# Moving side work between the slots of a selective-scan kernel: D, the FFN, delta's transposes and the normalising

### What is the reference?

```python
# u: [32, 1024, 512]; 16 states; rank 64
xn = layernorm(u)
delta_r, Bm, Cm = split(xn @ W_x.T, [64, 16, 16])
delta = softplus(delta_r @ W_dt.T + b_dt)
A_bar = exp(delta[..., None] * -exp(log_A))          # [b, l, d, n]
b_el  = delta[..., None] * Bm[:, :, None, :] * xn[..., None]
h[l]  = A_bar[l] * h[l-1] + b_el[l]                  # scan along l
y = einsum('bldn,bln->bld', h, Cm) + xn * D_param
xq, wq = fp8 rounding of xn and weight, each with the scale of its whole tensor
out = u + y + xq @ wq.T + bias
```

### What does the change do?

TensorE's D blocks move from slots 19, 23, 27, 31 to 38, 44, 49, 57. Each FFN block (four matmuls and the bias) is split into two halves of two matmuls, the bias with the second, at slots 20 to 47 in place of four whole blocks at 33, 36, 39, 42. BT and the four turns of delta come 12 and 16 slots sooner on TensorE; VectorE's four products duT come 15 slots sooner, BT on ScalarE 10, the four normalisations 4, so that each stands 13 slots behind its product in place of 2. VectorE's step of the fp8 rounding comes 2 slots later.

```diff
-         "BT": 37, "turn0": 46, "turn1": 49, "turn2": 52, "turn3": 55}
+         "BT": 25, "turn0": 30, "turn1": 33, "turn2": 36, "turn3": 39}
-D_AT = [19, 23, 27, 31]
-FFN_AT = [33, 36, 39, 42]
+D_AT = [38, 44, 49, 57]
+FFN_AT = [20, 26, 34, 35, 41, 42, 46, 47]
...
-          "BT": 40, "norm0": 50, "norm1": 53, "norm2": 56, "norm3": 59}
+          "BT": 30, "norm0": 46, "norm1": 49, "norm2": 52, "norm3": 55}
...
-DVE_AT = {"power0": 3, "power1": 5, "power2": 7, "power3": 8, "step": 14,
-          "turn0": 48, "turn1": 51, "turn2": 54, "turn3": 57}
+DVE_AT = {"power0": 3, "power1": 5, "power2": 7, "power3": 8, "step": 16,
+          "turn0": 33, "turn1": 36, "turn2": 39, "turn3": 42}
...
-            def add_ffn(K, q, i):
+            def add_ffn(K, q, i, half):
...
-                for c in range(NC):
+                for c in (2 * half, 2 * half + 1):
                     t.matmul(Y[i][:, :], xq[:, q, c, i * P:(i + 1) * P], wq[:, c], start=False, stop=False,
                              skip_group_check=True)
-                t.matmul(Y[i][:, :], one_r[:, 0:1].to_broadcast([2, P]), bias_r, start=False, stop=False,
-                         skip_group_check=True).then_inc(ffn_added, 1)
+                if half == 1:
+                    t.matmul(Y[i][:, :], one_r[:, 0:1].to_broadcast([2, P]), bias_r, start=False, stop=False,
+                             skip_group_check=True).then_inc(ffn_added, 1)
...
-                            add_ffn(K, q, FFN_AT.index(slot))
+                            add_ffn(K, q, *divmod(FFN_AT.index(slot), 2))
```

### What does the profiler show before the change?

The page is one execution under the profiler, slowest core; times in us unless marked ns, Lnnn a source line. Parts: engine busy times, 40 slices in busy tenths (PEclk is TensorE's granted clock), DMA queues, the critical chain, the costliest instruction groups (busy, mean ns, idle before and its releaser), DMA issues.

```text
span 1013.3 us, 17318 instructions; the slowest of 8 cores (1003.2 to 1013.3 us)
## 1 busy us (share of the span) xinstructions
PE 849.2 (84%) x6220; PEld 706.6 (70%) x6236; DVE 903.4 (89%) x893; ACT 909.7 (90%) x1720; POOL 699.2 (69%) x428
## 2 busy tenths in 40 slices
PE   3988988881589879988998898889879988997997
PEld 3878777770477767766776677677757766876875
DVE  2899999998788998899899889988998998899986
ACT  1898999998699899899989998999899899999982
POOL 0003000000699997997899899879998997999996
PEclk8697999995699999999999999999999999999999
DMA  8996999980013122311411221123113212111221
GB/s 256 329 312 227 296 337 345 343 285 18 14 39 93 44 47 81 95 49 41 133 42 42 94 85 47 48 84 85 43 52 110 71 42 82 47 42 52 95 57 58
DMA packets 40682, 118.13 MB, mean 117 GB/s; under 512 B 5043, under 2 KB 5043, under 8 KB 33430
## 3 DMA queue, kind: packets, MB, share of 16 engines
q1 hardware_dynamic: 40598, 117.04, 36.8%
HBM read 108.37 MB, written 8.65 MB: 115 GB/s over the span
## 4 chain that ended last, share of the span: by engine, by line
ACT 37%; DVE 29%; PE 23%; issue 5%; POOL 2%; SPq 1%; DMA 1%; DVEq 0%; POOLq 0%; ACTq 0%
ACT avals L538 16%; ACT bT L532 16%; DVE bT L824 11%; PE BP L1081 9%; DVE h L878 8%; PE Y L1040 5%; DVE bT L817 2%; POOL h L464 2%; DVE bT L819 2%; DVE bT L818 2%; ACT xn L493 2%; PE Y L1059 2%; PE M L953 2%; PE Y L1049 2%; PE M L966 1%
## 5 line engine op out<-in xcount | busy, mean ns | idle before, releaser
L464 POOL TENSOR_TENSOR h<-h,crep 128x1024 f32<-128x1024 f32 x256 | 603.3, 2370 | 31.7 <-DVE h L878 21.2
L1081 PE MATMUL BP<-ident,bT 128*128 128x128 f32 x2048 | 326.3, 283 | 72.0 <-DVE h L878 48.7
L532 ACT ACTIVATE bT<-duT,BT 128x512 f32<-128x512 f32 x512 | 360.3, 710 | 5.0 <-PE BP L1081 4.3
L538 ACT ACTIVATE avals<-delta,Aneg 128x512 f32<-128x512 f32 x512 | 358.0, 710 | 0.1
L1081 PEld LDWEIGHTS BP<-ident,bT 128*128 128x128 f32 x2048 | 231.0, 142 | 169.1 <-DVE h L878 101.9
L878 DVE TENSOR_TENSOR_SCAN h<-avals,state,BP 128x512 f32<-128x512 f32 x256 | 310.9, 1264 | 31.1 <-PE BP L1081 22.7
L878 DVE TENSOR_TENSOR_SCAN h<-avals,BP 128x512 f32<-128x512 f32 x256 | 298.1, 1206 | 45.1 <-PE BP L1081 40.4
L1040 PE MATMUL Y<-ident,h 128*128 128x128 f32 x2048 | 307.0, 274 | 2.1 <-POOL h L464 2.1
L1040 PEld LDWEIGHTS Y<-ident,h 128*128 128x128 f32 x2048 | 240.5, 141 | 2.8 <-POOL h L464 2.8
L462 POOL COPY state<-h 128x2 f32<-128x2 f32 x128 | 25.1, 196 | 193.1 <-DVE h L878 193.1
L1019 PEld LDWEIGHTS BP<-xt 128*128 128x128 f32 x426 | 57.2, 205 | 42.7 <-ACT xt L549 42.1
(11 more groups left out here) (165 smaller groups left out, 887.4 us busy)
## 6 DMA issues: line engine op xcount, KB each, us to landing
crep<-c_rows SPq DMA_DIRECT2D x128, 256.0 KB, 3.2
h<-in_L_attn_u SPq DMA_DIRECT2D x27, 1024.0 KB, 9.5
avals<-in_L_attn_u SPq DMA_DIRECT2D x26, 1024.0 KB, 9.8
duT<-in_L_attn_u SPq DMA_DIRECT2D x9, 1024.0 KB, 9.8
xt<-in_L_attn_u SPq DMA_DIRECT2D x8, 1024.0 KB, 7.9
out<-xt SPq DMA_DIRECT2D x8, 1024.0 KB, 6.1
delta<-in_L_ffn_weight SPq DMA_DIRECT2D x1, 1024.0 KB
c_rows<-dbl SPq DMA_DIRECT2D x8, 32.0 KB, 7.4
```

Of the source, the lines that this page charges most:

```text
L464: g.tensor_tensor(hn, hn, crep[:, step % NCREP].unsqueeze(1).to_broadcast([P, NC // 2, L]), ALU.mult).then_inc(prod_done, 1)
L532: ins = a.activation(bT[:, s % NB, i], duT[:, q, i], ACT.Copy, scale=BT[:, q, i, n:n + 1])
L538: a.activation(avals[:, (K * NS + n) % NA, c], delta[:, q, c], ACT.Exp, scale=Aneg[:, c, n:n + 1]).then_inc(a_ready, 1)
L1081: last = t.transpose(BP[unit % NBP][:, j * P:(j + 1) * P], bT[:, buffer, j, c * P:(c + 1) * P], ident[:, :])
```

### How long did it take before?

| what | value |
|---|---|
| time, median of 3 runs | 1013.29 us (1012.41 to 1015.01) |
| the profiled execution's own time | 1015.08 us |
| its span on the slowest core (cores 1003.2 to 1013.3 us) | 1013.3 us |
| busy: ScalarE, VectorE, TensorE, GpSimd | 909.7, 903.4, 849.2, 699.2 us |
| start of the first normalisation (L493) in two chunks after each other | 619.25 and 712.11 us: 92.9 us a chunk |
| VectorE scans L878, 256 from an initial state and 256 from zero | mean 1264 and 1206 ns |
| ScalarE decays L538 and B terms L532, 512 each | mean 710 ns each |
| chain that ended last, by engine | ACT 37%, DVE 29%, PE 23% |

### What was expected?

Three engines run almost in balance, ScalarE feeding the scans; its removed waits, 3.3 + 0.9 = 4.2 us a chunk, less 1 us returning, leave about 3.3 us in each of seven chunks, 23 us: 990 us, range 976 to 1004.

### Faster or slower?

Faster: a run takes 1.6% less time than it did.

The changed kernel takes 998.33 us (median of four, 994.93 to 1001.03) against 1014.15 us for the kernel before, run beside it: a ratio of 0.9843, 95% interval 0.9809 to 0.9878, or 15.8 us less. The forecast was 990 us, 976 to 1004.

A forecast was written before the change was run, and what follows sets the result against it.

The forecast's parts named there:

- which waits go: ScalarE's waits at a chunk's first normalisation, 3.3 us, and mostly at BT, 0.9 us, end: at most 4.2 us a chunk.
- what the spreading does: After FFN blocks, slots 33 to 42: scans' stalls, 3.6 us a chunk, perhaps halve, delaying the tile-freeing product less.
- what comes back: At the next chunk's transposes and projection ScalarE waits 1 us; about 3.3 us kept in each of seven chunks.
- The feared case: Slots 30 to 47: turns, FFN halves, D blocks each stall scans 0.9 us; about 1022 us; chance of slower 0.06.

### Why was the prediction right in direction and too large in size?

**The main cause.** ScalarE sets the pace: in each chunk of 512 positions it has 88.7 us of work, and its waits come on top. The change took two of these waits away, the one at the normalisation, whose tile VectorE frees (3.4 us a chunk on core 4), and the one at BT, its copy of B out of the transposed projection (0.9 us); another, at the projection of the next chunk, grew, and ScalarE's waits on core 4 went from 4.9 to 2.6 us a chunk. The time fell by 15.8 us. Two things did it. The normalisation no longer stands two slots behind the product that frees its tile: moving only the four normalisations further back in the kernel before gave 8.0 us. And TensorE's side work is spread: D and the FFN halves in their new slots alone gave 12.1 us, with ScalarE's waits at 3.6 us a chunk; that they stall the scans less, so that ScalarE waits less for them, is the likely way and not shown. With turns, BT and normalisations moved alone it was 10.7 us. Where TensorE's clock stayed at 1.00, both together took 18.8 us from six chunks; the clock, which fell more often in the changed kernel, took back 4.8 us of it in the mean of the cores.

**Right: which waits go.** The forecast read the waits at the normalisation and at BT, 4.2 us a chunk, as what the change removes; both rows are gone after. It counted both in seven chunks; the one at the normalisation comes in six (20.2 us in all on the slowest core before).

**Too low: what the spreading does.** Halves were said to stall the scans perhaps half as much as the 0.9 us of a whole block. Of four gaps a chunk one of 0.54 us was left in the chunk shown. And the spreading was counted only as making the product that frees the tile less late. It ended the wait at BT as well (4.6 us in five chunks), with BT where it had been.

**The step that failed: what comes back.** The forecast let ScalarE meet the next chunk's transposes and projection for 1 us a chunk, took GpSimd to bind in the first and the last chunk alone, and had no term for TensorE's clock: 3.3 us kept in each of seven chunks, 23 us. At a clock of 1.00 the runs have 18.8 us in six chunks, 3.1 a chunk, so that the size nearly fits; but that is luck, as the mechanism was another. Second halves of a sequence kept 4.2 to 4.8 us, first halves 1.0 to 2.2.

The reason in first halves is GpSimd: a copy of the scans' last column precedes each product, products start 2.58 us apart, and 32 of them with four roundings take 91 us; first halves took 91.2 us at a clock of 1.00 (the very first 92.4), second halves 89.3 to 89.6. TensorE, in order, waits for the last products and is late with the next chunk's transposes and projection, where ScalarE's wait grew to 1.9 us a chunk. The number was there to read: products lay 2.56 us apart in the trace before (257.29 and 259.85 us), but the forecast took GpSimd's mean over all chunks, 83.43 of 90 us, in which first and second halves are mixed.

The rest is TensorE's clock. Behind some of TensorE's waits, for GpSimd's product (2.39 us) or for ScalarE's softplus (2.35 and 2.85 us on core 4), it fell to the lower level for a few us, four matmuls took 1.1 us in place of 0.6, and the chunk got longer: a first half took 91.2 us at a mean clock of 1.00 and 94.2 at 0.96. In the profiled executions 20 of 48 chunks on the eight cores had a clock below 1.00 after and 6 before, which cost 6.0 and 1.2 us a core: the larger part of the 7.2 us by which the 23 were too many. With the copies left out of the changed kernel, and with them the state that they carry into the second half, all chunks of core 4 took 89.2 to 90.2 us and the time was 981.9 us; of these 16.5 us some 7.2 are the copies' own and 5.3 the clock's in the same six chunks. Left out of the kernel before, the copies gave 4.3 us.

The Trainium skill, in Perfetto Trace Analysis, section Optimization Strategy, says that a kernel may have several regimes in which the most contended engine changes over time. The trace agrees: ScalarE works 88.7 of 89.3 us in a second half, and GpSimd's 91 us fill the 91.2 of a first.

**The feared case did not come.** Turns, FFN halves and D blocks crowded into slots 30 to 47 were to stall the scans by 0.9 us each at the worst, for about 1022 us, a time that does not follow from the 4 us a chunk beside it. They did not: one gap of 0.54 us was left in the chunk shown. Where whole FFN blocks shared slots with turns, gaps of 0.48 to 0.74 us stood (1004.8 us in all).

**Open.** Whether the earlier turns and BT add to the 8.0 us of the wait alone can't be told from the times: the intervals of 8.0 and 10.7 us overlap. At a clock of 1.00 six chunks took 7.5 us less with the wait alone and 10.5 with all the moves, one execution each, which speaks for some 3 us. Why one wait of TensorE is followed by a lower clock and another of the same length is not stays open, and the clock chunk by chunk was read in one execution of each kernel. Over whole executions the mean of the cores' clocks was 0.944 to 0.956 in the four of the changed kernel, 0.955 to 0.963 in thirteen of the kernel before and 0.958 to 0.963 in the four without the copies. With the normalisations two slots behind the early products (1010.3 us) ScalarE waited for the load of x, so the distance from the product was not tested there. VectorE's rounding step, two slots later, was not tried alone.

### What carries over to other kernels?

Where several engines in order have nearly the same load, keep a ledger of the one that sets the pace: its work in a period plus its waits is the period, and a change is worth the waits it removes less those that appear at the next place where the engines meet. Work the next limit out for each kind of period from the distance between starts, not from a mean of busy time over all of them. Before calling a shortfall a limit, compare periods at the same granted clock: here 10.7 and 12.1 us made only 15.8 in the time, while at a clock of 1.00 the same two repairs took 10.5 and 9.8 us from six chunks alone and 18.8 together.

### What did the runs show of the hardware that was not expected?

TensorE's granted clock was 0.81 from about 690 to 840 us on cores 2 and 3 in the profiled execution of the changed kernel, between its two levels of 1.2 and 2.4 GHz, and 1.00 on core 0 of the same die over that time. Right ahead of it, from 660 to 680 us, TensorE on core 2 was busy for 19.9 of 20 us at 1.00. Core 2 and then core 4, each in windows of 92 and 97 us (busy us of PE, PEld, DVE, ACT, POOL; then the clock):

```profile
647.00:739.00 92.00, 87.41 (x617) 74.49 (x616) 81.86 (x78) 88.93 (x144) 87.83 (x63) 0.89 0.23 70
739.00:836.00 97.00, 94.45 (x617) 80.19 (x616) 86.11 (x78) 89.43 (x144) 85.81 (x45) 0.81 0.21 66
```

```profile
647.00:739.00 92.00, 82.17 (x606) 68.52 (x604) 79.26 (x75) 86.75 (x141) 86.31 (x60) 0.96 0.23 68
739.00:836.00 97.00, 87.62 (x654) 71.49 (x653) 92.32 (x84) 96.02 (x157) 89.68 (x48) 1.00 0.26 77
```

Core 2 did one chunk in the 97 us of the second window, TensorE busy in 94.45 of them; core 4 did the same chunk in 89.6 us. TensorE, which is not the limit at 1.00, is nearly full at 0.81. Cores 2 and 3 ended at 998.9 and 999.2 us, the other six between 988.1 and 994.5; without the 7.5 us that this chunk lost neither would have been the slowest.

The second surprise is that a tiny copy can matter that much: 0.19 us of GpSimd's time, 0.26 to 0.27 us with its wait, ahead of each product in first halves, was worth 16.5 us of 998 once nothing else bound there, about a third of it by way of TensorE's clock.
